# Order of the first loads, an early K projection and eight places for O in a fused attention block on eight cores

## The chip, the cores and the metric

One Trainium2 chip. The kernel runs on 8 cores, each with two of the 16 sequences and no exchange between cores. The metric is the device time in microseconds of the slowest core.

## The reference, cut to what matters

```python
Q, K, V = (split_heads(x @ W.T, 16) for W in (WQ, WK, WV))   # x 16 x 2048 x 1024, heads of 64
scores = where(causal, Q @ K.T / sqrt(64), -1e9)
out = merge_heads(softmax(scores) @ V) @ WO.T
x = layernorm(x + out)
# second half: RMS norm, rounding to 8 bit levels per row, product with int8 weights
x_q = activation_quant(simple_rms_norm(x))
x = layernorm(x + (x_q @ (w_int8 * weight_scale).T + bias))
```

## The kernel before, in words

A core's two sequences are cut into eight chunks of 512 rows (chunks 0 to 3 are the first sequence). For each chunk the kernel projects K, Q (transposed, eight head pairs of 128 columns, 8 matmuls of 128x512 each) and V (four row tiles by two halves of 512 columns, 8 matmuls each), does causal attention of the chunk's rows against all K and V of its sequence so far, multiplies with WO, adds x, and does the norm, the rounding and the int8 product (FFN).

The kernel writes its instructions engine by engine with semaphores by hand. At build time a planner orders the work of TensorE. It keeps a list `main` of fillers; a filler is one group of 8 matmuls into one of two PSUM banks (`eight`, L313, in four pieces of two matmuls, all recorded on L324), and `done` adds the copy out of PSUM (L352 on ScalarE, L356 on VectorE, or a sum into Z, L749 and L908). `take` (L252) takes the first filler of the list that is ready by the planner's clock. Attention runs in units: a unit is one head pair against one or two blocks of 128 keys: two sets of S matmuls (`emit_s`, L531), one exp on ScalarE from PSUM into PT (L559), a mask on GpSimd for diagonal blocks (L574), later the O matmuls (`emit_pv`, L640). Units go by pairs: S of pair p, then O matmuls of pair p-1, with two gaps. In each gap `fill` issues pieces of fillers, as many as are left, divided by the gaps left in the chunk (L1099). Chunk 0 has 8 head pairs of 3 units, 12 pairs, 24 gaps; chunk 1 has 7 units a head pair.

When a head pair's O is complete (`o_out`, L662), VectorE takes the reciprocal of the sums (L678), multiplies and writes bf16 into OS (L682), and SyncE issues a DMA transpose from OS into QO (L694), from where the WO fillers read. OS has two places of 512 columns, used in turn: the place is i % 2 for the running number i of the head pair, and VectorE waits for the transpose of i - 2 before it writes (L672). The O matmuls of the next head pair wait until VectorE has emptied the one place of O in PSUM (L624). A WO filler waits for all eight transposes of its chunk (L741) and is ready 5500 planner nanoseconds after the last O.

All weights come as fp32 from HBM and are cast to bf16 by DMAs that GpSimd issues, in the order of L166 to L181: half of x of chunk 0, WK 0, the other half of x, WQ 0, then WK and WQ 1 to 3 in turn (slices of 256 output columns, 0.5 MB landed, each serves two fillers), WV in two halves of 1 MB, x transposed of chunk 1 (1 MB), WO and W8 (2 MB each). XT1 holds x of chunk 1, XT0 that of chunks 0, 2 and 5. The x of chunk 2 is loaded once all 24 projections of chunk 0 are done (`next_xt`, L450). These are one DMA queue (software); SyncE's DMAs are the other (hardware): the four tiles of x for the sum (Z, L726) and BIAS (L1005) that are issued when the prefix is over, the transposes, and the stores of y.

Before chunk 0's attention stands a prefix (L992 to L999): 24 fillers, K and Q of chunk 0 by turns and then all of V of chunk 0. In chunk 0 the fillers are K, V and half of Q of chunk 1 (`chunk_list`, L1010); the other half of Q (`late`) is carried into chunk 1 in `carry`.

Of the kernel before, what the change touches and what calls it, by code (L numbers as in the profile page):

```python
# [9 lines left out]
BF16 = mybir.dt.bfloat16  # L10
# [43 lines left out]
def build_nc():  # L54
# [13 lines left out]
    with ExitStack() as ctx:  # L68
        e = ctx.enter_context

        def at(name, shape, dtype, key, skip=0):
            return nc.alloc_sbuf_tensor_at(name, shape, dtype,
                                           offset=OFF[key] + skip)
# [14 lines left out]

        Q16 = at("Q16", [128, 1024], F16, "q16")
        QB = at("QB", [128, 1024], BF16, "q16")  # L90
        QT8 = at("QT8", [128, 2048], BF16, "qt8")
        BIAS = at("BIAS", [128, 1024], F32, "bias")
        MASK = at("MASK", [128, 128], BF16, "mask")
# [15 lines left out]
            sem["wq%d" % j] = e(nc.semaphore("sem_wq%d" % j))  # L109
        for j in range(2):  # L110
            sem["wv%d" % j] = e(nc.semaphore("sem_wv%d" % j))
            sem["ot%d" % j] = e(nc.semaphore("sem_ot%d" % j))
        sem["tr"] = e(nc.semaphore("sem_tr"))
        for j in range(NZ):
# [25 lines left out]
        def ap(t, off, *dims):  # L140
            return bass.AP(t, off, [list(d) for d in dims])


        def wslice(w_h, W, c0, c1, key):
            def f(eng):
                src = ap(w_h, c0, (D, 128), (128 * D, 8), (1, c1 - c0))
                dst = ap(W, c0, (8192, 128), (1024, 8), (1, c1 - c0))
                eng.dma_start(dst, src).then_inc(sem[key], 16)  # L148
            emit("g", f)
            return bump(key, 16)  # L150

        def xt_load(dst_t, g, k0, k1, key):
            b, qc = g // 4, g % 4

            def f(eng):
                src = ap(xt_h, b * D * S + k0 * 128 * S + qc * 512,
                         (S, 128), (128 * S, k1 - k0), (1, 512))
                dst = ap(dst_t, k0 * 512, (4096, 128), (512, k1 - k0),
                         (1, 512))
                eng.dma_start(dst, src).then_inc(sem[key], 16)  # L160
            emit("g", f)
            return bump(key, 16)

        tok_xt = {}
        tok_w = {}
        x0a = xt_load(XT0, 0, 0, 4, "x0a")  # L166
        tok_w["k", 0] = wslice(wk_h, WK, 0, 256, "wk0")
        x0b = xt_load(XT0, 0, 4, 8, "x0b")
        tok_w["q", 0] = wslice(wq_h, WQ, 0, 256, "wq0")
        tok_xt[0] = (x0a, x0b)  # L170
        for j in range(1, 4):
            tok_w["k", j] = wslice(wk_h, WK, 256 * j, 256 * j + 256,
                                   "wk%d" % j)
            tok_w["q", j] = wslice(wq_h, WQ, 256 * j, 256 * j + 256,
                                   "wq%d" % j)
        for j in range(2):
            tok_w["v", j] = wslice(wv_h, WV, 512 * j, 512 * j + 512,
                                   "wv%d" % j)
        tok_xt[1] = (xt_load(XT1, 1, 0, 8, "xt"),)
        tok_w["o"] = wslice(wo_h, WO, 0, 1024, "wo")  # L180
        tok_w["8"] = wslice(w8_h, W8, 0, 1024, "w8")  # L181

# [188 lines left out]
        def proj_filler(which, g, i):  # L371

            W = WQ if which == "q" else WK
            X = xt_of(g)

            def pieces(n):
                return eight(
                    n,
                    lambda kk: W[:, kk * 1024 + i * 128:
                                 kk * 1024 + i * 128 + 128],  # L380
                    lambda kk: X[:, kk * 512:kk * 512 + 512],
                    lambda: (tok_w[which, i // 2],) + tok_xt[g])

            def done(n):
                en = evac_engine(state["g"])
                if which == "q":
                    sl = (g * 8 + i) % 16
                    dst = QO[:, sl * 512:sl * 512 + 512]
                else:
                    c0 = i * 2048 + (g % 4) * 512  # L390
                    dst = KT[:, c0:c0 + 512]
                wait(en, t_tok())
                tok = copy_out(en, dst, bank_of(n), en)
                (tok_q if which == "q" else tok_k)[g, i] = tok
                proj_left[g] -= 1
                if proj_left[g] == 0:
                    later(2500.0, lambda: next_xt(g, t))
                t = t_tok()
                return tok

            def ready():
                if g not in tok_xt:
                    return False
                if which == "q" and g >= 2:
                    return wo_left.get(g - 2, 8) == 0
                if which == "k" and g == 4:
                    return state["s_done"].get(3, -1) >= i
                return True
            return Filler((which, g, i), 1728.0, ready, pieces, done)
# [252 lines left out]
        def o_out(su, hp):  # L662

            g, q0, nq = subs[su]
            i = su * 8 + hp
            state["o_done"][su] = hp
            if (g, hp) == (3, 7):
                pv_end = t_tok()
                later(2000.0, lambda: xt5_load(pv_end))
            wait("v", t_tok())  # L670
            if i >= 2:
                wait("v", tok_ot[(i - 2) // 8, (i - 2) % 8])  # L672
            o0 = (i % 2) * 512
            r0 = 168 + (i % 2) * 8
            o_at, o_head, _ = o_place(su, hp)

            def f(eng):
                eng.reciprocal(ap(SM, r0, (256, 128), (4, 2), (1, nq)),  # L678
                               ap(ps, o_at + 64, (4096, 128), (o_head, 2),
                                  (65, nq)))  # L680
                eng.drain()
                eng.tensor_tensor(  # L682
                    ap(OS, o0, (1024, 128), (64, 2), (128, nq), (1, 64)),
                    ap(ps, o_at, (4096, 128), (o_head, 2), (65, nq), (1, 64)),
                    ap(SM, r0, (256, 128), (4, 2), (1, nq), (0, 64)),
                    ALU.mult).then_inc(sem["v"], 1)
            emit("v", f)
            dve_load(1100.0)
            tok_oe[su, hp] = bump("v")

            wait("y", tok_oe[su, hp])
            c0 = ((g * 8 + hp) % 16) * 512 + q0 * 128
            key = "ot%d" % (i % 2)
            emit("y", lambda eng: eng.dma_start_transpose(  # L694
                ap(QO, c0, (8192, 128), (128, nq), (1, 128)),
                OS[:, o0:o0 + nq * 128]).then_inc(sem[key], 16))
            tok_ot[su, hp] = bump(key, 16)
            if hp == 7:
                later(5500.0, lambda: state["ot_all"].add(su))
# [289 lines left out]
        emit("v", consts_fn)  # L989
        tok_consts2[0] = bump("v")  # L990

        for i in range(8):  # L992
            main.append(proj_filler("k", 0, i))
            main.append(proj_filler("q", 0, i))
        for dc in range(2):
            for r in range(4):
                main.append(v_filler(0, r, dc))
        while main or st["open"]:
            step()  # L999

# [9 lines left out]
        def chunk_list(g):  # L1010

            P = [4 * (g - 1) + r for r in range(4)]
            wo = [[wo_filler(n, dc) for dc in range(2)] for n in P] \
                if g else [[]] * 4
            ff = [[ffn_filler(n, dc) for dc in range(2)] for n in P] \
                if g else [[]] * 4
            if g + 1 < NCH:
                k = [[proj_filler("k", g + 1, i)] for i in range(8)]
                q = [[proj_filler("q", g + 1, i)] for i in range(8)]
                v = [[v_filler(g + 1, r, dc)] for dc in range(2)  # L1020
                     for r in range(4)]
            else:
                k = q = v = [[]] * 8
            late = []
            if g == 3:
                order = [wo[0], wo[1], k[0], ff[0], wo[2], k[1],
                         ff[1], wo[3], k[2], q[0], ff[2],
                         q[1], k[3], q[2], ff[3], v[0], v[1], q[3],
                         v[2], v[3]]
                late = [v[4], v[5], v[6], v[7], k[4], q[4], k[5], q[5],  # L1030
                        k[6], q[6], k[7], q[7]]
            else:
                order = [wo[0], wo[1], k[0], k[1], k[2], k[3], ff[0],
                         wo[2], k[4], k[5], ff[1], k[6], wo[3], k[7],
                         v[0], ff[2], v[1], v[2], v[3], ff[3],
                         v[4], v[5], v[6], v[7], q[0], q[1], q[2], q[3]]
                late = [q[4], q[5], q[6], q[7]]
                if g == 2:
                    order, late = order + late, []
            return sum(order, []), sum(late, [])  # L1040
# [4 lines left out]
            fl += [ffn_filler(n, dc) for n in tiles for dc in range(2)]  # L1045
            return fl

        carry = []
        pairs = {}
        for p in range(len(units) // 2):  # L1050
            pairs.setdefault(subs[units[2 * p][0]][0], []).append(p)
# [130 lines left out]
```

## Time and profile before

| what | us |
| --- | --- |
| median of three runs (lowest, highest) | 1059.05 (1003.38, 1085.48) |
| the profiled execution's own time | 1004.11 |
| its span (core 2, the slowest) | 1002.6 |
| spans of the other cores | 994.9 to 1001.9 |
| PE busy, share of the span | 907.1, 90% |
| ACT busy | 687.2, 69% |
| DVE busy | 519.0, 52% |
| first S matmul of chunk 0, of chunk 1 | 63.92, 125.47 |

Times of rows are microseconds from the start of the span of the core named. PE is TensorE's matmuls, DVE is VectorE, ACT ScalarE, POOL GpSimd, SP SyncE. The span lies inside the execution's own time. A wait "A <- B" is idle time of A's engine that ended when B did. Unless another core is named, rows are those of core 2.

### The profile page before, as it was taken

What the parts mean: (1) busy time and instruction counts of PE and PEld (TensorE: products, weight loads), DVE (VectorE), ACT (ScalarE), POOL (GpSimd) and SP (SyncE); (2) the same over time, 40 slices, a digit from 0 to 9 for tenths busy, and PEclk for the clock granted to TensorE, in tenths of its full rate; (3) what the DMA queues carried; (4) which work ended last, traced back from release to release, by engine and by line L of the source; (5) the groups of instructions that cost most, each with busy time, mean ns of one, the idle gap of its engine ahead of it and who ended that gap; (6) DMA issues with size and microseconds to landing.
All of it is one profiled execution on the core that took longest, in us unless ns stands there. A gap on an engine that the chain in (4) does not pass through costs nothing.

```text
span 1002.6 us, 22536 instructions; the slowest of 8 cores (994.9 to 1002.6 us)
## 1 busy us (share of the span) xinstructions
PE 907.1 (90%) x8267; PEld 409.9 (41%) x8416; DVE 519.0 (52%) x1263; ACT 687.2 (69%) x713; POOL 227.4 (23%) x290
## 2 busy tenths in 40 slices
PE   3894999999999989999999999999799999999863
PEld 1342444444444433434444444444344444444421
DVE  0110147744786327653127747762477523776675
ACT  0133666776877789999744566777577779999931
POOL 5021322231122121221223232232122211222101
PEclk9997999999999999999999999999899999999897
DMA  9999333250223141221154251144413210114212
GB/s 117 146 178 182 65 45 42 64 147 13 28 64 101 54 53 28 79 44 62 37 66 66 64 148 23 33 107 94 49 33 102 74 44 10 25 26 146 62 56 63
DMA packets 99289, 71.18 MB, mean 71 GB/s; under 512 B 70384, under 2 KB 88816, under 8 KB 99184
## 3 DMA queue, kind: packets, MB, share of 16 engines
q1 hardware_dynamic: 78368, 50.87, 20.5%
q0 software_dynamic: 20816, 18.88, 14.8%
q8 instruction: 70, 1.15, 0.5%
q14 instruction: 35, 0.29, 0.1%
HBM read 55.05 MB, written 16.78 MB: 72 GB/s over the span
## 4 chain that ended last, share of the span: by engine, by line
PE 77%; DMA 8%; ACT 6%; issue 3%; DVE 3%; POOL 1%; DVEq 0%; POOLq 0%; ACTq 0%; SPq 0%
PE ps L324 47%; PE ps L640 16%; PE ps L531 14%; ACT PT L559 5%; DMA WV<-wvt 4%; DMA QO<-OS 2%; DMA XT<-xt 1%; DVE OS L682 1%; DMA QT<-QB 1%; POOL PT L574 1%; ACT Q L844 1%; POOL WK L148 0%; POOL WQ L148 0%; DVE SM L678 0%; DVE Z L749 0%
## 5 line engine op out<-in xcount | busy, mean ns | idle before, releaser
L559 ACT ACTIVATE PT<-ps,SM 128x1024 bf16<-128x1024 f32 (+2 forms) x576 | 586.2, 1066 | 151.8 <-PE ps L531 149.8
L574 POOL TENSOR_TENSOR PT<-PT,MASK 128x256 bf16<-128x256 bf16 (+1 forms) x184 | 158.2, 867 | 506.0 <-ACT PT L559 505.8
L640 PE MATMUL ps<-VX,PT 128*128 128x65 bf16 x4352 | 235.1, 195 | 25.4 <-DVE OS L682 22.6
L640 PEld LDWEIGHTS ps<-VX,PT 128*128 128x128 bf16 x4352 | 179.2, 98 | 177.0 <-issue 141.9
L531 PE MATMUL ps<-QO,KT 64*128 64x512 bf16 (+1 forms) x1504 | 193.3, 325 | 10.9 <-ACT PT L559 10.2
L324 PE MATMUL ps<-XT,WK 128*128 128x512 bf16 x486 | 126.0, 386 | 23.8 <-DMA XT<-xt 22.4
L324 PE MATMUL ps<-W,QT 128*128 128x512 bf16 x477 | 128.6, 385 | 17.5 <-DMA QT<-QB 13.8
L324 PE MATMUL ps<-WO,QO 128*128 128x512 bf16 x474 | 127.0, 378 | 4.2 <-issue 1.7
L324 PE MATMUL ps<-XT,WQ 128*128 128x512 bf16 x485 | 124.6, 380 | 2.5 <-DMA WQ<-wqt 1.1
L324 PE MATMUL ps<-WV,XT 128*128 128x512 bf16 x489 | 124.1, 383 | 2.7 <-DMA WV<-wvt 1.4
L531 PEld LDWEIGHTS ps<-QO,KT 64*128 64x128 bf16 x1504 | 51.7, 94 | 182.2 <-issue 177.3
L356 DVE CAST QO<-ps 128x512 bf16<-128x512 f32 x44 | 30.4, 691 | 109.8 <-PE ps L324 109.8
L678 DVE RECIPROCAL SM<-ps 128x8 f32<-128x8 f32 (+1 forms) x72 | 14.5, 202 | 133.8 <-PE ps L640 111.3
L749 DVE SCALAR_TENSOR_TENSOR Z<-ps,Z 128x512 f32<-128x512 f32 x64 | 44.1, 689 | 62.4 <-PE ps L324 60.5
L908 DVE SCALAR_TENSOR_TENSOR Z<-ps,SM,Z 128x512 f32<-128x512 f32 x64 | 48.0, 750 | 54.0 <-PE ps L324 52.8
L324 PEld LDWEIGHTS ps<-XT,WK 128*128 128x128 bf16 x512 | 44.4, 98 | 64.1 <-issue 26.2
L324 PEld LDWEIGHTS ps<-WV,XT 128*128 128x128 bf16 x512 | 44.6, 98 | 43.2 <-issue 4.2
L324 PEld LDWEIGHTS ps<-W,QT 128*128 128x128 bf16 x512 | 42.0, 99 | 48.7 <-issue 20.6
L324 PEld LDWEIGHTS ps<-XT,WQ 128*128 128x128 bf16 x512 | 43.2, 98 | 38.5 <-issue 3.0
L808 POOL TENSOR_TENSOR SM<-SM 128x2 f32<-128x2 f32 x32 | 25.5, 798 | 128.1 <-DVE SM L802 128.1
L324 PEld LDWEIGHTS ps<-WO,QO 128*128 128x128 bf16 x512 | 40.5, 97 | 30.0 <-issue 3.0
L844 ACT ACTIVATE Q<-Z,SM 128x1024 f16<-128x1024 f32 x32 | 39.6, 1239 | 17.0 <-DVE SM L831 16.9
(50 smaller groups left out, 546.5 us busy)
## 6 DMA issues: line engine op xcount, KB each, us to landing
Z<-x SPq DMA_DIRECT2D x32, 512.0 KB, 4.4
y<-Z SPq DMA_DIRECT2D x32, 512.0 KB, 2.8
XT<-xt POOLq DMA_DIRECT2D x7, 1024.0 KB, 12.5
WK<-wkt POOLq DMA_DIRECT2D x4, 512.0 KB, 21.4
WQ<-wqt POOLq DMA_DIRECT2D x4, 512.0 KB, 24.6
WV<-wvt POOLq DMA_DIRECT2D x2, 1024.0 KB, 42.2
WO<-wot POOLq DMA_DIRECT2D x1, 2048.0 KB, 70.6
W<-w8t POOLq DMA_DIRECT2D x1, 2048.0 KB, 87.1
```

Source lines behind the costliest of these rows:

```text
L324: mm = eng.matmul(out, lhs(kk), rhs(kk), start=(kk == 0), stop=(kk == 7), skip_group_check=True)
L356: emit("v", lambda eng: eng.tensor_copy(dst, src).then_inc(sem["v"], 1))
L531: last = eng.matmul(ps[:, (u % 2) * 1024 + s_ * 512 + c0: (u % 2) * 1024 + s_ * 512 + c0 + n], KT[p0:p0 + 64, hp * 2048 + k * 128: hp * 20 ...
L559: emit("s", lambda eng: eng.activation(dst, src, AF.Exp, bias=EB, scale=0.125).then_inc(sem["s"], 1))
L574: emit("g", lambda eng: eng.tensor_tensor(blk, blk, msk, ALU.mult).then_inc(sem["m"], 1))
L640: last = eng.matmul(ps[:, o_at + s_ * o_head + q * 65: o_at + s_ * o_head + q * 65 + 65], PT[:, pt0 + s_ * 512 + c0: pt0 + s_ * 512 + c0 + ...
L678: eng.reciprocal(ap(SM, r0, (256, 128), (4, 2), (1, nq)), ap(ps, o_at + 64, (4096, 128), (o_head, 2), (65, nq)))
L682: eng.tensor_tensor(ap(OS, o0, (1024, 128), (64, 2), (128, nq), (1, 64)), ap(ps, o_at, (4096, 128), (o_head, 2), (65, nq), (1, 64)), ap(SM ...
L749: emit("v", lambda eng: eng.scalar_tensor_tensor(z, bank_of(m), 1.0, z, ALU.mult, ALU.add).then_inc(sem["v"], 1))
L808: emit("g", lambda eng: eng.tensor_tensor(sm(n, 6, 8), sm(n, 30, 32), NHALF, ALU.pow).then_inc(sem["m"], 1))
L844: emit("s", lambda eng: eng.activation(Q16[:, :], zt(n), AF.Identity, bias=sm(n, 14, 15), scale=sm(n, 13, 14)).then_inc(sem["s"], 1))
L908: eng.scalar_tensor_tensor(z, bank_of(m), sm(n, 15, 16), z, ALU.mult, ALU.add).then_inc(sem["v"], 1)
```

## The change

The loads: all of WK comes right after x of chunk 0, then x transposed of chunk 1, then WQ, WV, WO, W8. The prefix is 28 fillers: K of chunk 0, K of chunk 1, Q of chunk 0 (eight each), and the first half of V of chunk 0 (four). The second half of V of chunk 0 opens the list of chunk 0, followed by the first half of Q of chunk 1 and V of chunk 1, 16 fillers in all; K of chunk 1 is no longer there. In chunk 0 the O of head pairs 0 and 1 goes to OS as before, that of 2 and 3 to the storage of Q16 and QB (O6), that of 4 to 7 to QT8, both unused until the first WO has been done; each of the eight transposes has a semaphore of its own, and VectorE's wait for the transpose of i - 2 is left out in chunk 0. From chunk 1 on it stands as before.

```diff
+        O6 = at("O6", [128, 1024], BF16, "q16")
...
+        for j in range(8):
             sem["ot%d" % j] = e(nc.semaphore("sem_ot%d" % j))
...
         x0b = xt_load(XT0, 0, 4, 8, "x0b")
-        tok_w["q", 0] = wslice(wq_h, WQ, 0, 256, "wq0")
         tok_xt[0] = (x0a, x0b)
         for j in range(1, 4):
             tok_w["k", j] = wslice(wk_h, WK, 256 * j, 256 * j + 256,
                                    "wk%d" % j)
+        tok_xt[1] = (xt_load(XT1, 1, 0, 8, "xt"),)
+        for j in range(4):
             tok_w["q", j] = wslice(wq_h, WQ, 256 * j, 256 * j + 256,
                                    "wq%d" % j)
         for j in range(2):
             tok_w["v", j] = wslice(wv_h, WV, 512 * j, 512 * j + 512,
                                    "wv%d" % j)
-        tok_xt[1] = (xt_load(XT1, 1, 0, 8, "xt"),)
...
-            if i >= 2:
+            if su:
                 wait("v", tok_ot[(i - 2) // 8, (i - 2) % 8])
-            o0 = (i % 2) * 512
+            out, o_row, o0 = OS, 1024, (i % 2) * 512
+            if su == 0 and i >= 2:
+                out, o_row, o0 = ((O6, 1024, (i - 2) * 512) if i < 4 else
+                                  (QT8, 2048, (i - 4) * 512))
...
-                    ap(OS, o0, (1024, 128), (64, 2), (128, nq), (1, 64)),
+                    ap(out, o0, (o_row, 128), (64, 2), (128, nq), (1, 64)),
...
-            key = "ot%d" % (i % 2)
+            key = "ot%d" % (i % 2 if i >= 8 else i)
...
-                OS[:, o0:o0 + nq * 128]).then_inc(sem[key], 16))
+                out[:, o0:o0 + nq * 128]).then_inc(sem[key], 16))
...
-        for i in range(8):
-            main.append(proj_filler("k", 0, i))
-            main.append(proj_filler("q", 0, i))
-        for dc in range(2):
-            for r in range(4):
-                main.append(v_filler(0, r, dc))
+        for w, g in (("k", 0), ("k", 1), ("q", 0)):
+            for i in range(8):
+                main.append(proj_filler(w, g, i))
+        for r in range(4):
+            main.append(v_filler(0, r, 0))
...
-            if g == 3:
+            if g == 0:
+                order = [q[0], q[1], q[2], q[3]] + v
+                late = [q[4], q[5], q[6], q[7]]
+            elif g == 3:
...
-        carry = []
+        carry = [v_filler(0, r, 1) for r in range(4)]
```

## Rows read from the trace of the kernel before

**Rows 1.** The page: engines' busy time; PE and its clock in 40 slices.
```profile
PE 907.1 (90%) x8267; PEld 409.9 (41%) x8416; DVE 519.0 (52%) x1263; ACT 687.2 (69%) x713; POOL 227.4 (23%) x290
...
PE   3894999999999989999999999999799999999863
...
PEclk9997999999999999999999999999899999999897
```

**Rows 2.** Waits of PE over the span: us in total, times, longest us.
```profile
PE ps L640 <- DVE OS L682: 22.6, 20, 12.5
...
PE ps L324 <- DMA WV<-wvt: 1.4, 1, 1.4
PE ps L324 <- DMA WQ<-wqt: 1.1, 1, 1.1
```

**Rows 3.** Cores: span and mean granted clock.
```profile
core 2: 1002.6 us, clock 0.977
...
core 6: 1001.9 us, clock 0.980
```

**Rows 4.** Timeline around 97 us (start, us), then windows (PEclk: third last).
```profile
96.65 0.21 DVE L678 RECIPROCAL SM<-ps 128x8 f32<-128x8 f32 x1 [18.05 <-DMA QO<-OS]
...
97.77 0.60 PE L640 MATMUL ps<-VX,PT 128*128 128x65 bf16 x8 [12.51 <-DVE OS L682]
...
95.00:100.00 5.00, 2.23 (x13) 1.14 (x14) 0.90 (x2) 0.00 (x0) 0.00 (x0) 0.50 1.15 170
100.00:105.00 5.00, 5.00 (x30) 1.85 (x29) 0.21 (x1) 2.67 (x3) 1.82 (x2) 0.62 1.23 189
```

**Rows 5.** Landings: BIAS (issued 65.9); transposes 1 and 2, 3, 4.
```profile
DMA to landing us min/median/max: 23.7/23.7/23.7
...
L694 SPq DMA_TRANSPOSE QO<-OS x2: 1329/1378/1427, 73.1 to 78.7; - x2
...
DMA to landing us min/median/max: 23.4/23.4/23.5
...
L694 SPq DMA_TRANSPOSE QO<-OS x1: 1190/1190/1190, 97.7 to 97.7; - x1
...
DMA to landing us min/median/max: 8.7/8.7/8.7
...
DMA to landing us min/median/max: 2.4/2.4/2.4
```

**Rows 6.** Landings of loads issued at 5.9, 7.6, 11.1, 13.7 and 67.8.
```profile
DMA to landing us min/median/max: 22.0/22.0/22.0
...
DMA to landing us min/median/max: 27.1/27.1/27.1
...
DMA to landing us min/median/max: 44.8/44.8/44.8
...
DMA to landing us min/median/max: 87.1/87.1/87.1
...
DMA to landing us min/median/max: 39.2/39.2/39.2
```

**Rows 7.** A window with one transpose; last: DMA share, GB/s.
```profile
115.00:120.00 5.00, 4.95 (x42) 2.37 (x42) 0.90 (x2) 3.93 (x6) 2.49 (x3) 1.00 0.13 26
```

**Rows 8.** Timeline of the prefix: a DMA issue on POOL, then PE.
```profile
5.90 0.92 POOL L148 DMA_DIRECT2D WQ<-wqt  x1
...
17.33 3.57 PE L324 MATMUL ps<-XT,WK 128*128 128x512 bf16 x8 [17.33 <-DMA XT<-xt]
...
26.46 1.89 PE L324 MATMUL ps<-XT,WK 128*128 128x512 bf16 x8
...
28.19 1.89 PE L324 MATMUL ps<-XT,WQ 128*128 128x512 bf16 x8
...
50.02 13.97 PE L324 MATMUL ps<-WV,XT 128*128 128x512 bf16 x63 [1.45 <-DMA WV<-wvt]
...
63.92 0.61 PE L531 MATMUL ps<-QO,KT 64*128 64x512 bf16 x6
```

**Rows 9.** Timeline: chunk 0's last O, chunk 1's first S, the first WO.
```profile
128.32 0.69 DVE L682 TENSOR_TENSOR OS<-ps,SM 128x512 bf16<-128x512 f32 x1
...
125.47 0.61 PE L531 MATMUL ps<-QO,KT 64*128 64x512 bf16 x6
...
136.46 0.59 PE L324 MATMUL ps<-WO,QO 128*128 128x512 bf16 x2 [0.94 <-issue]
```

**Rows 10.** Waits of PE to 250 us, core 6 (two rows) and core 3.
```profile
PE ps L640 <- DVE OS L682: 10.6, 3, 10.0
PE ps L324 <- DMA WV<-wvt: 2.7, 1, 2.7
...
PE ps L640 <- DVE OS L682: 13.3, 3, 12.7
```

## The prediction, made before the change was run

> **What bounds the kernel now.** I read the page first. Its first part has the engine PE busy for 907.1 us, 90% of the span, and the slices show where it is not: at the start, in the fourth slice, at the end [rows 1]. The granted clock falls in the fourth slice too (0.7). So the place of a saving must be one where PE stands still; work taken off another engine is worth nothing by itself. The waits of PE name the holes: 22.6 us before the O matmuls (L640) behind DVE's L682, of which one wait is 12.5 us; 1.4 us for WV and 1.1 us for WQ [rows 2]. Core 2 is the slowest, core 6 is 0.7 us shorter [rows 3]; each core must be asked, since a cut counts only as far as the next slowest core has it too.
>
> The large hole lies in chunk 0. DVE waits 18.05 us for a transpose QO<-OS before the third O (L678 at 96.65), and PE stands for 12.51 us before L640 at 97.77 [rows 4]. The chain is: OS has two places, the third O needs the first transpose to have landed, the next head pair's O matmuls need the third O out of PSUM. The first transpose was issued at 73.1 and landed 23.5 us later; in front of it on the same queue stand the four loads of Z and BIAS, and BIAS lands at 65.9 + 23.7 = 89.6 [rows 5]. The other queue is loaded all this time: W8 lands at 13.7 + 87.1 = 100.8, and x of chunk 2 at 67.8 + 39.2 = 107.0 [rows 6]. From the landings follows the price of one transpose beside a loaded queue: 7.0 us (89.6 to 96.6), 5.5 us (the second, issued at 78.7, at 102.1), 4.3 us (the third at 97.7 + 8.7 = 106.4); the fourth, alone, lands after 2.4 us [rows 5]. With the queue empty a stretch with one transpose has a DMA share of 0.13 over 5 us, 0.65 us of the sixteen engines [rows 7].
>
> After the hole PE runs at a granted clock of 0.50 and then 0.62 [rows 4]: with half speed (1.2 GHz of 2.4) and then full, 0.62 over 5 us means 3.8 us at half, so until 103.8. From 97.77 that is 6.0 us at half speed, 3.0 us lost.
>
> **The change, part by part.**
>
> *Eight places for O.* The third to eighth O of chunk 0 no longer wait for a transpose. That takes out 12.5 us of standing and 3.0 us of slow clock on core 2: 15.5 us. DVE's work is the same, only the destination differs. What is late next: with O free, the next wait of this kind is the one after the last unit of a head pair, where DVE needs 0.21 and 0.69 us (L678, L682) and PE has a gap of fillers in between. Chunk 0 had 20 fillers = 80 pieces over 24 gaps (3.3 a gap); now 16 fillers, 64 pieces, 2.7 a gap. A gap of two pieces is 0.86 us, less than O's 1.0 us from start to end. Four such places, up to 0.3 us each; with exps that come a little closer to their matmuls I take 0.5 us, bounds 0 and 2 us (2 is a fifth of all other O waits, 22.6 - 12.5, in rows 2).
>
> *Order of the loads and the prefix.* Count in transfers of 0.5 MB landed (one slice of WK or WQ, half a WV, half of a chunk's x). Before: the sixth lands at 5.9 + 22.0 = 27.9, the eighth at 7.6 + 27.1 = 34.7, the fourteenth (WV's second half) at 11.1 + 44.8 = 55.9 [rows 6]. The engine POOL issues the same number of DMAs, each of about the same 0.9 us [rows 8], so I keep the landing times by position and change what stands in each: WK's last slice becomes the sixth, x of chunk 1 the seventh and eighth, WQ the ninth to twelfth, WV's first half the thirteenth and fourteenth. The start of PE at 17.33 stays, as the first three do. One filler takes 1.73 us (26.46 to 28.19) [rows 8]. K of chunk 0: eight fillers, the seventh starts at 29.9 and finds its slice (27.9), the eighth ends at about 33.4. K of chunk 1 must wait for 34.7: 1.3 us. From 34.8 come 20 fillers in a row (K of chunk 1, Q, V's first half): Q's third pair is due at 55.6 where before all twelve positions were in before 50.02, V at 62.5 against 55.9. So no further wait, and the first S comes at 34.8 + 20 x 1.728 + 0.1 = 69.5 instead of 63.92 [rows 8]. That is 5.6 us later with four fillers (6.9 us) more done, which chunk 0 and its carry no longer have to do: a gain of 1.3 us. It is the two waits of 1.1 and 1.4 us that go, less the new 1.3 us, the rest rounding. Bounds: if positions land a slice later (3.4 us) it is a loss of 2 us; if x of chunk 1 lands earlier, a gain of 2.5 us.
>
> *Moved loads.* Z and BIAS hang on the end of the prefix and are issued 5.6 us later; their first user is the first WO filler, over 40 us on. x of chunk 2 waits for V of chunk 0, whose second half now lies inside chunk 0: some 15 us later than 67.8, but it was behind W8 anyway and lands near 107 to 110, while K of chunk 2 is projected after 125. Both are hidden. POOL's masks are queued behind the wait of this load only for matmuls that PE has passed.
>
> *The wait that could take its place.* The eight transposes all have one more deadline, the first WO filler, which waits for all of them on PE. Before, it starts 8.1 us after the last O of chunk 0 (136.46 against 128.32) and 11.0 us after chunk 1's first S (125.47) [rows 9]. Chunk 0 took 61.55 us from first S to first S; less 15.5 and less four fillers 39.1 remain. So chunk 1 begins at 69.5 + 39.1 + 0.5 = 109.1, the last O is at 112, its transpose is issued at 112.8, WO is due at 119.5 to 120. The transposes queue: BIAS lands at about 95.2, the first at 102.2, the second at 107.7, then the other queue runs dry (107 to 110). Third 112, the rest at 1.2 us each as SP issues them: last at 118 to 119. That is just in time, and I take nothing; at 2.4 us each, the landing time of a lone one, the last lands at 124 and PE waits 4.5 us.
>
> The trace has transposes slowed by a loaded neighbour queue (7.0, 5.5, 4.3 us) and hardly by their own work (0.65 us). The Trainium skill (DMA: Bandwidth & Descriptors, section Queues, rings and completion order) says that an engine takes turns between the queues that have work, packet by packet; by that rule five or six waiting transposes pay the high price for as long as W8 and x last, which speaks for a wait at WO, and by it alone the sum would lose the 4.5 us.
>
> **The sum.** Core 2: 1002.6 - 15.5 - 1.3 + 0.5 = 986.3. Core 6 has the shorter hole, 10.0 us, and 2.7 us for WV [rows 10] and 0.7 for WQ; with 2.3 us of slow clock taken in the same proportion, and 3.4 - 1.4 = 2.0 us in the prefix, it comes to 1001.9 - 10.0 - 2.3 - 2.0 + 0.5 = 988.1. It is the slowest core then. All after chunk 0 is shifted as a whole: the same fillers in the same order, PE at 90%. The profiled execution's time is 1004.11 for a span of 1002.6, 1.5 us around it. Forecast: 988.1 + 1.5 = 989.6, say **989 us**, 15 us or 1.5% less. Its own range is 982 to 996.
>
> The three runs shown have a median of 1059.05 and a lowest of 1003.38, and the profiled execution stands with the lowest. What spreads one program over 8% is not in this profile and the change does not touch it. The same 15 us off the median would be 1044; the upper end of my range reaches there, since a time taken from runs like those may lie there.
>
> **The rivals.**
> A. The backlog wins: WO waits for the last transposes. For: the order above leaves a margin of 1 us. Against: lone transposes cost 2.4 us, queued ones should overlap. Price 3 to 8 us (2.4 each from 107.7; or 5.5 for one more of them): 992 to 997.
> B. It ends slower than before: the transposes keep the other queue busy so long that each costs the 7.0 us of the first. From BIAS at 95.2 the eighth lands at 151, WO waits 31 us, and the time is 989 + 31 = 1020. The point from which it decides: the last landing must pass 119.5 + 15 = 134.5. Against: the fourth of before, issued at 105.8, was alone and had no such price, and the other queue has a fixed amount to move.
> C. More than 2% gained (984 and less): the slowest core must lose 20 us. The longest hole I found is 12.7 us, on core 3 [rows 10], with 3 us of clock and 3 of prefix waits 19 us, and other cores have less; it needs a later wait that the shift also heals.
> D. The hole does not go, since the first O of a head pair still waits for something else (O matmuls against DVE): then only the prefix's 1 us, 1003. Against: rows 4 name the transpose alone.
>
> **How the numbers follow.** Forecast 0.60, A 0.18, B 0.05, C 0.12, D 0.05. The bound that a measurement of this kernel can tell from no change is about 2%, 20 us. Faster by more comes from C and a little of the spread: 0.15. Within 2%: forecast, A, D and a part of B: 0.78. Slower: rest, 0.07. Range: 980 (a part of C) to 1046 (A, B, and the median's level).
>
> **What would show it.** Right: no wait of DVE L678 for QO<-OS; PE's fourth slice full and clock 1.00 there; one wait of PE for XT near 33 to 35 of 1 to 2 us in place of those for WQ and WV; first S near 69.5, chunk 1's first S near 109; WO's first filler near 120 without a long wait. Wrong: a wait of PE L324 for QO<-OS at WO, of L640 for L682 in chunk 0 again, first S later than 72, or slower stretches after 120 that were not there before.

## The result: 990.53 us, and the profile after

The changed kernel has a median of 990.53 us (990.15 to 1016.11, four runs); its profiled execution took 990.3 us. Against the kernel before the ratio is 0.9865 with a 95% interval of 0.9837 to 0.9894: 1.35% less, 13.6 us of 1004.11. In some executions of both kernels (1016.11 here; the median of before, 1031.77 over four runs, holds such ones) the cores of one die ran at a lower clock, and the ratio leaves these out. The time is 1.5 us above the predicted 989.

The page of the changed kernel, its span, PE and clock in 40 slices; then the view of the cores. These answer to [rows 1] and [rows 3].

```profile
span 988.5 us, 22689 instructions; the slowest of 8 cores (981.0 to 988.5 us)
...
PE   2899999999999999999999999999899999999854
...
PEclk9999999999999999999999999999999999999886
```

```profile
core 2: 984.7 us, clock 0.988
...
core 6: 984.0 us, clock 0.983
core 7: 988.5 us, clock 0.981
```

The fourth slice is full and the clock there whole. Cores 2 and 6, on which my sum was made, lose 17.9 us each; the slowest is now core 7, which loses 9.2 (997.7 before). The waits of PE on core 7, of the whole span, answer to [rows 2]; line numbers are four to nine higher than before (L324 is L328, L640 is L644, L682 is L691).

```profile
PE ps L328 <- DMA XT<-xt: 22.4, 3, 17.0
PE ps L328 <- DMA QT<-QB: 14.2, 4, 11.6
PE ps L644 <- DVE OS L691: 10.5, 19, 0.7
...
PE ps L644 <- DVE QT L691: 1.1, 2, 0.8
...
PE ps L644 <- DVE O L691: 0.4, 1, 0.4
```

The 12.5 us behind DVE are gone, the other waits of that line (22.6 - 12.5 = 10.1 before) stay at 10.5. WV and WQ are not in the list any more; XT has a new entry (the wait for x of chunk 1, shown below). New small ones stand behind the O that goes to the new places (QT, O). DVE itself, 60 to 125 us, has waits for PE alone, none for a transpose:

```profile
DVE SM L687 <- PE ps L644: 31.8, 7, 6.4
DVE QO L360 <- PE ps L328: 11.5, 4, 4.1
DVE VX L360 <- PE ps L328: 5.5, 2, 2.8
DVE SM L687 <- PE ps L328: 4.6, 1, 4.6
```

Timeline of PE on core 7, changed kernel: the prefix, the four waits for O in chunk 0 and chunk 1's begin (start, us, what, and in brackets the idle time before), and one of the windows over the prefix (third value from the end: granted clock). They answer to [rows 4], [rows 8] and [rows 9].

```profile
16.99 4.98 PE L328 MATMUL ps<-XT,WK 128*128 128x512 bf16 x16 [16.99 <-DMA XT<-xt]
22.47 10.52 PE L328 MATMUL ps<-XT,WK 128*128 128x512 bf16 x48 [0.49 <-ACT KT L356]
35.70 15.66 PE L328 MATMUL ps<-XT,WK 128*128 128x512 bf16 x64 [2.71 <-DMA XT<-xt]
51.20 13.98 PE L328 MATMUL ps<-XT,WQ 128*128 128x512 bf16 x64
65.01 7.07 PE L328 MATMUL ps<-WV,XT 128*128 128x512 bf16 x32
72.02 0.61 PE L535 MATMUL ps<-QO,KT 64*128 64x512 bf16 x6
...
80.40 0.42 PE L644 MATMUL ps<-VX,PT 128*128 128x65 bf16 x8 [0.36 <-DVE OS L691]
...
90.80 0.41 PE L644 MATMUL ps<-VX,PT 128*128 128x65 bf16 x8 [0.36 <-DVE O L691]
...
101.61 0.41 PE L644 MATMUL ps<-VX,PT 128*128 128x65 bf16 x8 [0.78 <-DVE QT L691]
...
112.01 0.41 PE L644 MATMUL ps<-VX,PT 128*128 128x65 bf16 x8 [0.36 <-DVE QT L691]
...
113.64 0.61 PE L535 MATMUL ps<-QO,KT 64*128 64x512 bf16 x6
...
123.52 0.59 PE L328 MATMUL ps<-WO,QO 128*128 128x512 bf16 x2
```

```profile
35.00:40.00 5.00, 4.30 (x13) 1.67 (x14) 0.00 (x0) 0.59 (x1) 0.00 (x0) 0.69 1.34 172
```

K of chunk 1 waits 2.71 us for its x, and behind that wait the clock is at 0.69: the 64 matmuls of K take 15.66 us where those of Q after them take 13.98, so 1.7 us are lost to half speed. The first S comes at 72.02. Chunk 0 lasts 41.62 us with four waits for O, 1.9 us in sum, and WO starts without any wait.

To compare kernels I use two marks, read from the timeline of PE on all eight cores of each profile and averaged: the first S, and the first WO. Up to the first WO all kernels here but e4_late have done the same fillers and attention (e3_spare has eight spare matmuls more). "S to S" is the time from the first S of chunk 0 to that of chunk 1; it holds 20 fillers in the kernels with the old prefix and in e4_late, 16 in those with the new one. The first two rows are the profiles of the comparison above; on which chip they were taken is not on record. The others were taken on chip 0 in two later sessions, in which the kernel before had medians of 1001.40 us (13 runs, beside e1_places to e4_late) and 1000.55 us (7 runs, beside the rest). So a mark of the row "before" is not to be subtracted from one further down without care; the ratios are each made with runs of the same session.

| kernel | first S | chunk 0, S to S | first WO | ratio to before |
| --- | --- | --- | --- | --- |
| before | 63.93 | 57.75 to 61.55 | 134.54 | 1 |
| changed | 70.65 | 41.62 | 122.15 | 0.9865 |
| e1_places | 62.19 | 46.01 | 119.23 | 0.9858 |
| e2_order | 69.10 | 55.2 to 56.1 | 134.55 | 1.0022 |
| e3_spare | 69.45 | 41.63 | 120.95 | 0.9875 |
| e4_late | 69.04 | 46.10 | (four fillers more) | 0.9884 |
| e1_again | 62.24 | 46.01 | 119.28 | 0.9876 |
| after_again | 69.34 | 41.64 | 120.86 | 0.9885 |
| e5_four | 62.33 | 46.01 to 46.25 | 119.40 | 0.9881 |
| e6_late_z | 62.21 | 47.6 to 48.4 | 121.25 | 0.9910 |

### The profile page after: what moved, and what is told of

The parts are those of the page before. It is cut to its first block, busy times and chain, and to the rows that moved or that the text cites. A ratio compares the mean times of both kernels' runs of the same rounds, so it can differ in the third digit from the quotient of the medians.

```text
span 988.5 us, 22689 instructions; the slowest of 8 cores (981.0 to 988.5 us)
## 1 busy us (share of the span) xinstructions
PE 915.3 (93%) x8416; PEld 409.9 (41%) x8416; DVE 520.0 (53%) x1265; ACT 686.2 (69%) x711; POOL 228.0 (23%) x290
## 3 DMA queue, kind: packets, MB, share of 16 engines
q8 instruction: 70, 1.15, 0.5%
## 4 chain that ended last, share of the span: by engine, by line
PE 82%; DMA 5%; ACT 5%; DVE 3%; issue 3%; POOL 1%; DVEq 0%; SPq 0%; POOLq 0%; ACTq 0%
PE ps L328 51%; PE ps L644 16%; PE ps L535 15%; ACT PT L563 4%; DMA XT<-xt 4%; DMA QT<-QB 1%; DVE OS L691 1%; POOL PT L578 1%; ACT Q L853 0%; DVE SM L687 0%; POOL WK L150 0%; ACT Z L969 0%; DVE Z L917 0%; DVE Z L758 0%; DVE SM L790 0%
## 5 line engine op out<-in xcount | busy, mean ns | idle before, releaser
L644 PE MATMUL ps<-VX,PT 128*128 128x65 bf16 x4352 | 234.8, 195 | 14.8 <-DVE OS L691 10.5
L644 PEld LDWEIGHTS ps<-VX,PT 128*128 128x128 bf16 x4352 | 178.9, 98 | 166.3 <-issue 131.6
L535 PE MATMUL ps<-QO,KT 64*128 64x512 bf16 (+1 forms) x1504 | 192.5, 324 | 10.6 <-ACT PT L563 9.8
L328 PE MATMUL ps<-W,QT 128*128 128x512 bf16 x512 | 137.6, 389 | 15.7 <-DMA QT<-QB 14.2
L328 PE MATMUL ps<-XT,WK 128*128 128x512 bf16 x512 | 129.6, 388 | 22.9 <-DMA XT<-xt 22.4
L328 PE MATMUL ps<-WO,QO 128*128 128x512 bf16 x512 | 134.5, 378 | 0.9 <-issue 0.9
L328 PE MATMUL ps<-XT,WQ 128*128 128x512 bf16 x512 | 128.4, 378 | 0.0
L328 PE MATMUL ps<-WV,XT 128*128 128x512 bf16 x512 | 126.9, 378 | 0.0
L360 DVE CAST QO<-ps 128x512 bf16<-128x512 f32 x40 | 27.6, 691 | 92.4 <-PE ps L328 92.4
L328 PEld LDWEIGHTS ps<-XT,WK 128*128 128x128 bf16 x512 | 45.3, 99 | 67.9 <-issue 29.6
L328 PEld LDWEIGHTS ps<-W,QT 128*128 128x128 bf16 x512 | 42.4, 99 | 50.7 <-issue 23.6
L328 PEld LDWEIGHTS ps<-WV,XT 128*128 128x128 bf16 x512 | 43.7, 97 | 38.9 <-issue 0.2
L328 PEld LDWEIGHTS ps<-XT,WQ 128*128 128x128 bf16 x512 | 43.0, 97 | 36.0
L328 PEld LDWEIGHTS ps<-WO,QO 128*128 128x128 bf16 x512 | 40.6, 97 | 29.1 <-issue 1.6
## 6 DMA issues: line engine op xcount, KB each, us to landing
XT<-xt POOLq DMA_DIRECT2D x7, 1024.0 KB, 10.6
```

The source lines that it names most:

```text
L328: mm = eng.matmul(out, lhs(kk), rhs(kk), start=(kk == 0), stop=(kk == 7), skip_group_check=True)
L360: emit("v", lambda eng: eng.tensor_copy(dst, src).then_inc(sem["v"], 1))
L535: last = eng.matmul(ps[:, (u % 2) * 1024 + s_ * 512 + c0: (u % 2) * 1024 + s_ * 512 + c0 + n], KT[p0:p0 + 64, hp * 2048 + k * 128: hp * 20 ...
L644: last = eng.matmul(ps[:, o_at + s_ * o_head + q * 65: o_at + s_ * o_head + q * 65 + 65], PT[:, pt0 + s_ * 512 + c0: pt0 + s_ * 512 + c0 + ...
```

## Experiments

### e1_places: the eight places alone

The edit is the part of the change that concerns OS, O6, QT8 and the semaphores, on the kernel before; the loads, the prefix and the fillers of chunk 0 stay.

```diff
-            if i >= 2:
+            if su:
                 wait("v", tok_ot[(i - 2) // 8, (i - 2) % 8])
...
+            if su == 0 and i >= 2:
+                out, o_row, o0 = ((O6, 1024, (i - 2) * 512) if i < 4 else
+                                  (QT8, 2048, (i - 4) * 512))
```

> The eight places for O alone, loads and prefix as before. My theory: the places carry the whole gain. First S stays near 63.9, no wait of DVE for a transpose in chunk 0, clock 1.00 between 80 and 105, chunk 0 (first S to first S, 20 fillers) takes 46 us where it took 61.5, waits for O in chunk 0 under 1 us since a gap has 3.3 pieces, first WO near 121 without a wait; time 988 to 991, ratio to before about 0.986. Rival 1, that the order of the loads and the early K projection carry a part: then this is 2 us or more slower than the changed kernel, its first WO 2 us or more later than the 120 to 123.5 there. Rival 2, that eight places only work with the later start: the transposes queue up longer here and WO waits for them by 3 to 8 us, 993 to 998.

Measured: 988.28 us (986.61 to 989.14), ratio 0.9858 (0.9825 to 0.9890). Timeline and waits to 250 us of PE on its slowest core, core 1, and the window that held the hole:

```profile
62.30 0.61 PE L533 MATMUL ps<-QO,KT 64*128 64x512 bf16 x6
...
108.31 0.61 PE L533 MATMUL ps<-QO,KT 64*128 64x512 bf16 x6
...
119.34 0.59 PE L326 MATMUL ps<-WO,QO 128*128 128x512 bf16 x2 [0.99 <-issue]
```

```profile
PE ps L642 <- DVE OS L687: 0.6, 2, 0.4
```

```profile
80.00:100.00 20.00, 20.00 (x163) 9.36 (x162) 2.99 (x8) 14.06 (x20) 8.21 (x11) 1.00 1.11 179
```

PE is busy for 20.00 of 20 us where it stood before, and chunk 0 lasts 46.01 us. The whole gain is there without the new order; rival 1 falls. Rival 2 falls too: WO waits for no transpose, though the third one (issued at 83.1) took 20.0 us to land.

### e2_order: the new order with two places

```diff
-            if su:
+            if i >= 2:
                 wait("v", tok_ot[(i - 2) // 8, (i - 2) % 8])
...
-            if su == 0 and i >= 2:
+            if False:
...
-            key = "ot%d" % (i % 2 if i >= 8 else i)
+            key = "ot%d" % (i % 2)
```

> Order of the loads, prefix and fillers as in the changed kernel, O with its two places and its waits as before. My theory: the hole is back. The first transpose is issued near 80 and lands near 100 to 101, the third O is due near 90, so PE stands 10 to 11 us and then loses about 3 us to the low clock; first S 68.5 to 72, first WO near 135 to 137; time 1001 to 1005, ratio 0.998 to 1.001. Rival 1 (the order carries a part of the gain): 998 to 1000, first WO near 133 or earlier. Rival 2 (the order costs): over 1006.

Measured: 1004.08 us, ratio 1.0022 (1.0005 to 1.0038). Timeline of its slowest core, core 4, around the third O, and the windows behind it:

```profile
98.39 0.21 DVE L687 RECIPROCAL SM<-ps 128x8 f32<-128x8 f32 x1 [15.78 <-DMA QO<-OS]
...
99.51 0.60 PE L644 MATMUL ps<-VX,PT 128*128 128x65 bf16 x8 [11.97 <-DVE OS L691]
```

```profile
95.00:100.00 5.00, 0.49 (x9) 0.52 (x10) 0.90 (x2) 0.00 (x0) 0.00 (x0) 0.50 1.17 180
100.00:105.00 5.00, 5.00 (x21) 1.57 (x19) 0.00 (x0) 2.24 (x3) 0.43 (x1) 0.50 0.64 97
```

The hole is back, 12 us and the low clock behind it. The order brings nothing without the places. The ratio lies a little above the 0.998 to 1.001 expected: the order alone costs 0.2%. The mean span of the eight cores, over the executions that the ratio uses, says the same with less scatter: 998.7 us here (eight executions), 995.8 us for the kernel before beside it (13), so the order alone costs about 2.9 us. That the first WO is at 134.55 as in the profile of before (134.54) hides this, since that profile is of another session and began its first S 1.7 us later than the four profiles of the old prefix on chip 0 (63.93 against 62.24 in the mean).

### e3_spare: matmuls inside the wait for x of chunk 1

```diff
-        for w, g in (("k", 0), ("k", 1), ("q", 0)):
+        def spare(eng):
+            for _ in range(8):
+                eng.matmul(ps[:, 2048:2560], WK[:, 0:128], XT0[:, 0:512],
+                           start=True, stop=True, skip_group_check=True)
+        for i in range(8):
+            main.append(proj_filler("k", 0, i))
+        while main or st["open"]:
+            step()
+        emit("t", spare)
+        for w, g in (("k", 1), ("q", 0)):
```

> The changed kernel with 8 more matmuls of 128x512 between K of chunk 0 and K of chunk 1, into a part of PSUM that nothing uses then (work added, nothing left out). My theory: they lie inside the wait for x of chunk 1 (1.1 to 2.9 us in the eight cores), the remaining wait is 0 to 1.2 us, the clock between 33 and 42 is 1.00 in all eight cores, and the first S comes at 68.5 to 70 in all of them, where it came at 71 to 72 in five; 1 to 2 us less, time 988.5 to 990. Rival, that the low clock there does not come from the wait but from the chip's mood: five of eight cores show it again, the first S is later by up to 1.7 us.

Measured: 989.61 us, ratio 0.9875 (0.9849 to 0.9901); clock 1.00 between 33 and 42 in all eight cores. Timeline of its slowest core, core 2:

```profile
32.88 1.89 PE L1003 MATMUL ps<-XT,WK 128*128 128x512 bf16 x8
34.88 13.97 PE L328 MATMUL ps<-XT,WK 128*128 128x512 bf16 x64
48.70 13.98 PE L328 MATMUL ps<-XT,WQ 128*128 128x512 bf16 x64
```

The eight spare matmuls fill the gap and K of chunk 1 runs at full speed, as I expected. But it proves less than I wanted: e2_order and e4_late have the prefix of the changed kernel without spare matmuls, and the low clock shows in none and in one of their eight cores. Their first S is at 69.10 and 69.04, that of e3_spare at 69.45. So the spare matmuls may keep the clock up where it would have fallen, and they cost about 0.4 us where it would not.

### e4_late: more pieces for the gaps of chunk 0

```diff
                 order = [q[0], q[1], q[2], q[3]] + v
-                late = [q[4], q[5], q[6], q[7]]
+                order += [q[4], q[5], q[6], q[7]]
```

> The changed kernel with the other half of Q of chunk 1 (four fillers) done in chunk 0 and not carried into chunk 1. My theory of the O waits: with 80 pieces over 24 gaps the waits for O in chunk 0 fall from 2.3 us to under 0.6, and chunk 0 takes 41.6 + 6.9 - 1.8 = 46.7 us; chunk 1 has 144 pieces over 56 gaps (2.6) and may get such waits itself; time the same within 2 us. Rival, that O waits come from VectorE's own latency whatever the gap: they stay at 2.3 us, chunk 0 takes 48.5 us.

Measured: 990.81 us, ratio 0.9884 (0.9853 to 0.9915). In the waits of PE on core 7 from 71 to 117 us, its chunk 0, there is no row at all; from 117 to 250 us, chunk 1 and the start of chunk 2, there are these:

```profile
PE ps L644 <- DVE OS L691: 2.0, 3, 1.1
PE ps L535 <- ACT PT L563: 0.8, 2, 0.6
```

Chunk 0 lasts 46.10 us with four fillers more (6.91 us) than the changed kernel's 41.62: 2.43 us less than that sum. 1.9 us of it are the four named waits for O, which are gone; the other 0.5 us carries no name in the list of waits. Chunk 1 has fewer pieces a gap now, and there stand 2.0 us for O and 0.8 us for exps, where the changed kernel has 0.4 us for O on its core 7 in the same stretch. The theory of the gaps holds (less left than I expected in chunk 0, the cost in chunk 1 as feared), and the time does not move.

### e1_again and after_again: places alone and the change on one chip

> The eight places alone once more, beside the changed kernel on the same chip. By the first run of it against the profile of the changed kernel (first WO at 118.4 to 120.0 against 120.0 to 123.5) the new order of loads and fillers costs 1 to 3 us on top of the places: then this is 985 to 989 and 1 to 3 us faster than the changed kernel. Rival, that the order costs nothing and the 2.3 us were the difference of two chips: both within 0.5 us.

> The changed kernel itself, once more. 1 to 3 us slower than the places alone by my theory, the same within 0.5 us by the rival. The low clock between 33 and 42 us, in five of eight cores the first time, in one and in none of eight in two other kernels with the same prefix: if it is a matter of the single execution, the number of cores that have it is another one than five, and the first S comes at 68 to 70 in those that don't.

Measured: places alone 987.79 us, ratio 0.9876 (0.9856 to 0.9896); the changed kernel 989.44 us, ratio 0.9885 (0.9868 to 0.9901). The medians are 1.65 us apart in the direction of my theory, the first WO 1.6 us (119.28 and 120.86), but the intervals of the ratios overlap widely: the time of the slowest core alone does not show that the new order costs something on top. The mean span of the eight cores does: 982.7 to 984.0 us in the four executions of the places alone, 984.6 to 985.1 us in the three of the changed kernel that the ratio uses, 1.4 us apart in the mean and without overlap. So 1.4 us of what the places bring is lost again to the new order of loads and fillers, which the section on the prediction takes apart.

The low clock shows in one core of eight this time. Timeline of PE on core 0 and on core 5 of this run, and then the window from 35 to 40 us, core 0 first:

```profile
35.04 15.58 PE L328 MATMUL ps<-XT,WK 128*128 128x512 bf16 x63 [2.17 <-DMA XT<-xt]
...
35.97 13.97 PE L328 MATMUL ps<-XT,WK 128*128 128x512 bf16 x64 [2.54 <-DMA XT<-xt]
```

```profile
35.00:40.00 5.00, 4.96 (x16) 1.95 (x17) 0.00 (x0) 0.58 (x1) 0.00 (x0) 0.67 1.38 170
...
35.00:40.00 5.00, 4.03 (x19) 1.87 (x20) 0.31 (x1) 0.59 (x1) 0.00 (x0) 1.00 1.33 159
```

After a wait of 2.17 us the clock fell to its lower level for a while (0.67 in the window is a mixture of 0.5 and 1), after one of 2.54 us it did not. The length of the wait alone does not say it.

### e5_four: four places are enough

On the kernel before, with O6 but without QT8:

```diff
-            if i >= 2:
-                wait("v", tok_ot[(i - 2) // 8, (i - 2) % 8])
+            back = 4 if su == 0 else 2
+            if i >= back:
+                wait("v", tok_ot[(i - back) // 8, (i - back) % 8])
...
+            if su == 0 and i % 4 >= 2:
+                out = O6
```

> The kernel before with four places for O in chunk 0 (OS and the storage of Q16), the wait being for the transpose of i - 4. With eight places the transposes land near 93 to 94, 99 and 103; the fifth O is due near 95 and waits for the first, the sixth near 100 for the second, the seventh near 105 for the third. My theory: waits of under 2 us in all, no low clock, time within 2 us of the eight places (986 to 990). Rival, that with fewer places each transpose is still late: a hole of 5 us or more before the fifth O with a low clock behind it, 993 to 997.

Measured: 988.5 us, ratio 0.9881 (0.9866 to 0.9895). The waits of DVE from 60 to 120 us on its slowest core, core 4, hold none for a transpose:

```profile
DVE SM L683 <- PE ps L642: 40.9, 8, 7.3
DVE QO L358 <- PE ps L326: 5.9, 2, 4.1
DVE VX L358 <- PE ps L326: 5.5, 2, 2.8
```

I had expected up to 2 us of waits; there are none on this core, and chunk 0 lasts 46.01 us on most cores. On two cores, 3 for the fifth O and 6 for the sixth, what VectorE waited for last was a transpose. Waits of DVE on core 3, 60 to 120 us:

```profile
DVE SM L683 <- DMA QO<-OS: 5.6, 1, 5.6
```

Most of these 5.6 us DVE would have stood idle anyway (it stands 4.6 to 5.0 us before most other O of that core), and PE lost 0.25 us: chunk 0 lasts 46.25 us there. Four places are enough here, with little to spare: the first transpose of core 3 landed at 93.53, the fifth O began at 93.62.

### e6_late_z: what stands in front of the transposes

On the kernel before, with two places: the four loads of Z and that of BIAS leave the end of the prefix and are issued behind the sixth transpose of chunk 0.

```diff
+            if (su, hp) == (0, 5):
+                first_loads()      # the four x_load and BIAS
...
-        wait("y", t_tok())
-        for n in range(NZ):
-            x_load(n)
```

> The kernel before with two places for O, but Z's four loads and BIAS are issued after the sixth transpose of chunk 0 and not ahead of the first. If what stands in front of the transposes on their own queue makes the hole (my theory), the first transpose lands within 8 us of its issue at 72, the hole before the third O is under 2 us, and the time is 987 to 992. If the other queue's weights do it (rival), the first transpose still lands 15 us or more after its issue and the hole stays at 8 us or more: 997 to 1002. Z is used by the first WO fillers near 120, so a wait there of up to 3 us is possible in the first case.

Measured: 991.38 us, ratio 0.9910 (0.9894 to 0.9927). The first transpose of its slowest core, core 5, issue and landing, then the third O and the waits of PE to 250 us:

```profile
L694 SPq DMA_TRANSPOSE QO<-OS x1: 1919/1919/1919, 71.7 to 71.7; - x1
...
DMA to landing us min/median/max: 12.9/12.9/12.9
```

```profile
84.62 0.21 DVE L678 RECIPROCAL SM<-ps 128x8 f32<-128x8 f32 x1 [7.46 <-DMA QO<-OS]
```

```profile
PE ps L640 <- DVE OS L682: 2.6, 3, 1.9
```

Both causes are there. Of the 23.5 us of the first transpose before [rows 5], about 10.6 go when Z and BIAS are out of its way; 12.9 are left, 10.5 more than a lone transpose's 2.4, with the weights on the other queue and nothing of its own queue ahead. That the other queue makes these 10.5 us is read from this pairing; no run here empties that queue. The share of the own queue shows once more in the same execution: the seventh transpose, issued at 108.6 just behind BIAS and after x of chunk 2 had landed on the other queue (95.4), takes 9.4 us and lands at 118.0, 0.7 us after BIAS (117.4). The measured 12.9 us is neither the under 8 us of my theory nor the 15 of the rival. The hole shrinks to 1.9 us and the clock between 70 and 110 us stays at 1.00 on all eight cores, so about three quarters of the gain come from the order of five DMAs alone, with no new storage: 9.2 us of the 12.1 to 13.1 that four or eight places bring.

## Why the prediction was right and wrong

**The mechanism: right.** The places for O carry the gain: e1_places has it whole, e2_order has none. DVE's wait, the hole of PE and the low clock behind it went together, as "takes out 12.5 us of standing and 3.0 us of slow clock" said. From first S to first WO core 2 took 72.54 us before and 57.04 us with the places alone: 15.50 us less, 15.5 predicted. Core 6 took 69.38 us: 12.34 less, 10.0 + 2.3 predicted. The mean of the eight cores is 13.6 us. (The 57.04 us are the same on seven of the eight cores of e1_places and 57.05 on the eighth, since PE no longer waits for a transfer there, so they can be set against a profile of another session.)

**What a measurement can tell: the step that failed most.** "The bound that a measurement of this kernel can tell from no change is about 2%, 20 us" put a forecast of 15 us less under no change, and gave that 0.78. The interval of the ratio is 0.3% to either side, and 1.35% less lies far from no change. The runs shown then, 1003 to 1085, had made me take their scatter for the accuracy of a comparison; the two sets of runs of the kernel before on chip 0 lie within 998.5 to 1006.6 and 1000.4 to 1001.9. The upper end of 1046, carried over from the median of those runs, rests on the same confusion.

**The terms of the sum.** The table sets the forecast against the profiles of before and of the change, in us gained up to the first WO (minus: lost). The hole is the time from first S to first WO before, less 57.04; the waits for O are the same stretch of the changed kernel (51.50 us) plus 6.91 us for four fillers, less 57.04; the prefix is 6.91 us less the shift of the first S.

| term | core 2: forecast, measured | core 6: forecast, measured | mean of eight: measured |
| --- | --- | --- | --- |
| hole and low clock | 15.5, 15.50 | 12.3, 12.34 | 13.57 |
| prefix, beyond its four fillers | 1.3, -0.55 | 2.0, 3.06 | 0.19 |
| waits for O | -0.5, -1.37 | -0.5, -1.37 | -1.37 |
| first WO earlier | 16.3, 13.58 | 13.8, 14.03 | 12.39 |
| after the first WO | 0, 4.3 | 0, 3.9 | 0.8 |
| span | 16.3, 17.9 | 13.8, 17.9 | 13.2 |

**O waits in chunk 0: mis-sized.** "I take 0.5 us, bounds 0 and 2 us" was too small. The four named waits are 1.9 us; chunk 0 as a whole is 2.5 us longer than with the places alone (41.62 against 46.01 less 6.91 for four fillers), beyond the upper bound. 1.15 us of it come back between chunk 1's first S and the first WO (9.88 us against 11.03), where the kernel with the places alone stands 0.99 us before WO; 1.4 us remain. This is the 1.4 us that the change costs over the places alone. The cause is the one named, a gap too short for VectorE. At 90.80 PE is 1.22 us from the end of O to its restart, with two pieces of 0.86 us in the gap: 0.36 us, three times, where I had set up to 0.3. At 101.61 it is 0.78 us, since VectorE begins only at 100.49, 0.5 us after the end of O at 99.97: by the trace what it waited for last there was a filler's matmul (L328), not O.

**The prefix: mis-sized, and measured against one execution.** "A gain of 1.3 us": in the pair of the comparison it is 0.2 us in the mean, and on chip 0 nothing: the new prefix has its first S at 69.16 (mean of e2_order, e4_late, after_again), the old one at 62.24 (e1_places, e1_again, e5_four, e6_late_z). That is 6.92 us for four fillers of 1.728, 6.91. I had compared with 63.92 of one execution, and four others of that same prefix start S 1.7 us earlier on average; whether the chip or the single execution makes that is not shown. The wait for x of chunk 1 is as forecast in its place, 1.1 to 2.9 us over the cores instead of 1.3, and takes the place of WQ's and WV's.

**The clock in the prefix: put at nothing.** The sum has no term for a low clock behind the new wait. It falls there in five cores of eight in the profile of the change, core 2 among them, and in none, one and one of eight in three others of the same prefix; each time K of chunk 1 takes 1.6 to 1.7 us more (core 2 lost these 1.7 us, core 6 did not). Why it falls in one core and not in another, at waits of the same length, stays open.

**"All after chunk 0 is shifted as a whole": not core by core.** Cores 2 and 6 gained another 4.3 and 3.9 us after the first WO, core 7 lost 1.9 of its 11.1. The slowest core was not core 6, forecast at 988.1 and measured at 984.0, but core 7, and in other executions of the same kernel core 1 or 5. Spans of equal cores scatter by 7 us in one execution, and which is last is not a property of the core. So that the forecast of 989, with its own range of 982 to 996, came within 1.5 us of 990.53 is in part luck: the hole was sized well, the other terms were off by up to 1.9 us, and the remainder of the span moved by more than that. The mean over the cores (13.2 us less) is the steadier measure.

**Rival A, WO waits for the backlog: did not come.** Landings on core 7 of the changed kernel, of the transposes issued at 80.3, 90.7, 101.5 and 117.2 (answering to [rows 5]), and of W8, issued at 13.7 (to [rows 6]):

```profile
DMA to landing us min/median/max: 20.4/20.4/20.4
...
DMA to landing us min/median/max: 16.3/16.3/16.3
...
DMA to landing us min/median/max: 7.1/7.1/7.1
...
DMA to landing us min/median/max: 2.5/2.5/2.5
...
DMA to landing us min/median/max: 85.1/85.1/85.1
```

The first lands at 100.7 (102.2 forecast), the fifth at 108.7, the last at 119.7, and WO comes at 123.5: 3.8 us to spare where I had seen 1. The backlog clears once W8 (98.8) and x of chunk 2 (106.6) are in. e6_late_z has the first transpose alone on its own queue, beside the loaded other one: 12.9 us instead of 2.4. The Trainium skill (DMA: Bandwidth & Descriptors, section Queues, rings and completion order) says that engines alternate packet by packet between queues with work; the 12.9 us agree with that, though no row shows the turns themselves. The fourth transpose of before, which the prediction calls alone, was not quite: the third landed at 106.4 and x of chunk 2 at 107.0, after its issue at 105.8; the fifth and sixth, with nothing under way on SyncE's queue, took the same 2.4 to 2.5 us. The backlog did not decide the time: on core 7 the sixth to eighth transposes are issued at 106.8 and later, after the other queue has run dry. Rival B falls with this, C and D with the ratio and with DVE's waits.

## What to carry to other kernels

When the landing of a small transfer holds a chain up, count what is ahead of it on its own queue and what runs on the others: here four places instead of two did what eight did, and five bulk loads issued later did three quarters of it. A gap that has to cover another engine's latency is sized by its shortest filling, not by the mean of the chunk. And a forecast's uncertainty comes from runs made side by side: here they tell 0.3%, while single executions of one prefix differ by 1 to 2 us, so a term of that size needs an average over cores and executions. The mean span of the eight cores told 1.4 us apart where the slowest core's time could not.

## What the runs showed of the hardware

A DMA transpose of 128 KB within SBUF landed after 2.4 us alone and after 12.9 us beside a queue of casting loads with nothing ahead of it. With two earlier ones outstanding and the loads of the other queue under way, the issue itself was long: the row of the third transpose on core 1 of e1_places (durations in ns) has 6.88 us, the fourth 5.38 and the fifth 3.11, where a later one takes 1.2 us.

```profile
L699 SPq DMA_TRANSPOSE QO<-O x1: 6880/6880/6880, 83.1 to 83.1; - x1
```

The number outstanding alone does not make it, since the sixth there, with three outstanding at 100.7, took 1.46 us; what does is not shown. No engine waited for it here, since what SyncE had to do next was the next transpose. The clock behind a wait of 2 to 3 us fell in some cores and executions and stayed in others, at waits of the same length.
